# Norm statistics moved to ScalarE, and three buffers for the products with C, in a gated graph network followed by a Mamba block

### What is the reference?

```python
x = x + gnn(layernorm(x), adj)      # three rounds of gates
x = x + mamba_ffn(layernorm(x))

def gnn(h):                          # in_mat = out_mat = adj
    for _ in range(3):
        a = adj @ h;  av = concat([a, a])
        z = sigmoid(av @ w3.T + w3_b + h @ u3.T + u3_b)
        r = sigmoid(av @ w4.T + w4_b + h @ u3.T + u3_b)
        hv = tanh(av @ w5.T + w5_b + (r * h) @ u5.T + u5_b)
        h = (1 - z) * h + z * hv

def mamba_ffn(x):                    # 512 wide inside, 1024 channels, 16 states
    u, z = split((x @ W_fc1.T + b_fc1) @ W_in.T)
    u = silu(causal_conv4(u) + conv_b)
    dt, Bs, Cs = split(u @ W_xproj.T)
    delta = softplus(dt @ W_dt.T + b_dt)
    # per position: h = exp(delta * A) * h + delta * u * B;  y = sum over states of h * C
    y = (scan(...) + u * D) * silu(z)
    return (y @ W_out.T) @ W_fc2.T + b_fc2
```

### What was edited?

The mean and the variance of both norms are computed on ScalarE, by a copy with a running sum and a square with a running sum, instead of by VectorE's `bn_stats` and `bn_aggr`. GpSimd keeps only the power -1/2; ScalarE makes the shift of the norm too. `hc` and `hs` get three buffers, for which `uth` and `zth` share `u_sb` and some set-up tiles lie in other tiles; `dbu` stays at two. `LATE_C` shrinks from eleven steps to two, u is gated one step later, the product with `wx` is one step earlier (ScalarE reads it at the same step 17 as before), and the last output product is one step later.

```diff
-AT_STATS, AT_RSTD, AT_NORM, AT_T0, AT_ROUND, ROUND_STEPS = 0, 1, 2, 3, 5, 8
+AT_SQUARES, AT_RSTD, AT_NORM, AT_T0, AT_ROUND, ROUND_STEPS = 0, 1, 2, 3, 5, 8
-U_TAPS, U_TANH, U_GATE = 1, 2, 2
-AT_X, X_KEEP = 17, 0
+U_TAPS, U_TANH, U_GATE = 1, 2, 3
+AT_X, X_KEEP = 16, 1
-AT_OUT = (2, 2, 3, 3, 3, 3, 5, 8)
+AT_OUT = (2, 2, 3, 3, 3, 3, 5, 9)
-LATE_C = (2, 4, 6, 9, 20, 21, 23, 24, 26, 28, 31)
+LATE_C = (9, 15)
+DBU, HS, HC = 2, 3, 3
...
# ScalarE
+            def spread_of(kind, src, done):
+                act.wait_ge(totals, done)
+                fn(neg16[:, kind, :], total[:, kind, :], ACT.Copy, scale=-1.0 / (16 * D)).then_inc(neg16_done, 1)
+                act.wait_ge(neg16_done, done)
+                for b in range(GB):
+                    last = fn(h_tok[:, b, :], src[:, b, :], ACT.Square, bias=neg16[:, kind, b:b + 1],
+                              scale=1.0 / 16, accum_out=spread[:, kind, b:b + 1])
+                last.then_inc(spread_done, 1)
+                act.wait_ge(spread_done, done)
+                fn(ve[:, kind, :], spread[:, kind, :], ACT.Copy, bias=EPS).then_inc(moments, 1)
+                fn(neg[:, kind, :], total[:, kind, :], ACT.Copy, scale=-1.0 / D).then_inc(neg_done, 1)
+
             def normalise(kind, src, done):
+                act.wait_ge(neg_done, done)
+                act.wait_ge(rstd_done, done)
+                for b in range(GB):
+                    last = fn(nmr[:, kind, b:b + 1], neg[:, kind, b:b + 1], ACT.Copy, scale=rstd[:, kind, b:b + 1])
+                last.then_inc(shift_done, 1)
                 act.wait_ge(shift_done, done)
...
+                if n == AT_SQUARES:
+                    act.wait_ge(x_landed[g.par], 16 * g.half + 16)
+                    for b in range(GB):
+                        last = fn(h_tok[:, b, :], xin[:, g.par, b, :], ACT.Copy, accum_out=total[:, 0, b:b + 1])
+                    last.then_inc(totals, 1)
+                    spread_of(0, xin[:, g.par, :, :], 2 * g.n + 1)
...
                 if n == AT_X1:
-
-                    act.wait_ge(stats_done, 2 * g.n + 2)
+                    filled(GU - 2)
                     wait(act, x1_saved, 16 * g.n)
-                    fn(x1[:, :, :].rearrange("p b d -> p (b d)"),
-                       gb[:, :, :].rearrange("p a w -> p (a w)"), ACT.Copy).then_inc(gnn_read, 1)
+                    fn(x1[:, 0, :], gb[:, 0, :], ACT.Copy, accum_out=total[:, 1, 0:1]).then_inc(gnn_read, 1)
+                    fn(x1[:, 1, :], gb[:, 1, :], ACT.Copy, accum_out=total[:, 1, 1:2]).then_inc(totals, 1)
+                    spread_of(1, gb, 2 * g.n + 2)
...
-                    fn(uth[:, :, :], pb[:, :, :], ACT.Tanh, scale=0.5).then_inc(u_tanh, 1)
+                    fn(u_sb[:, :, :], pb[:, :, :], ACT.Tanh, scale=0.5).then_inc(u_tanh, 1)
...
-                    fn(zth[:, :, :], z_bank(p), ACT.Tanh, scale=0.5).then_inc(z_tanh, 1)
+                    fn(u_sb[:, :, :], z_bank(p), ACT.Tanh, scale=0.5).then_inc(z_tanh, 1)
# VectorE
-            def norm_stats(kind, src, done):
...
-                    last = nc.vector.bn_stats(stats[:, b, :], src[:, b, :])
...
-                    last = nc.vector.bn_aggr(mv[:, kind, b, :], stats[:, b, :])
...
-                    last = nc.vector.tensor_scalar(ve[:, kind, b:b + 1], mv[:, kind, b, 1:2], EPS, None, ALU.add)
...
-            def reused(steps, k, g):
-
-                before = steps[k - 2] - (STEPS if k < 2 else 0)
-                wait(dve, summed, STEPS * g.n + before + 1)
+            def reused(steps, slots, n, g):
+
+                back, k = divmod(steps.index(n) - slots, len(steps))
+                wait(dve, summed, STEPS * (g.n + back) + steps[k] + 1)
# GpSimd
             def rstd_of(kind, done):
                 pool.wait_ge(moments, done)
-                tt(neg[:, kind, :], mv[:, kind, :, 0], mone[:, :], ALU.mult).then_inc(neg_done, 1)
                 tt(rstd[:, kind, :], ve[:, kind, :], mhalf[:, :], ALU.pow).then_inc(rstd_done, 1)
-                pool.wait_ge(neg_done, done)
-                pool.wait_ge(rstd_done, done)
-                tt(nmr[:, kind, :], neg[:, kind, :], rstd[:, kind, :], ALU.mult).then_inc(shift_done, 1)
```

More of the change, by code:

```diff
@@ L67, with dbu_slot, hs_slot, hc_slot @@
 ON_POOL = tuple(n for n in range(STEPS) if n not in ON_DVE)
-LATE_C = (2, 4, 6, 9, 20, 21, 23, 24, 26, 28, 31)
+LATE_C = (9, 15)
 N_DVE, N_POOL = len(ON_DVE), len(ON_POOL)
+DBU, HS, HC = 2, 3, 3
+def dbu_slot(g, n):
+    return (STEPS * g.n + n) % DBU
+def hs_slot(g, n):
+    return (N_POOL * g.n + ON_POOL.index(n)) % HS
+def hc_slot(g, n):
+    return (N_DVE * g.n + ON_DVE.index(n)) % HC
 COLS = {}
@@ L136, in build @@
         mhalf = sb("mhalf", [P, GB])
-        mone = sb("mone", [P, GB])
         ones = sb("ones", [P, W], BF16)
@@ L141, in build @@
         bf2 = sb("bf2", [96, D], BF16)
-        bfc2_row = sb("bfc2_row", [1, D])
-        mid0 = sb("mid0", [P, 2 * W], BF16)
         xin = sb("xin", [P, 2, GB, D])
-        stats = sb("stats", [P, GB, 6])
-        mv = sb("mv", [P, 2, GB, 2])
+        total = sb("total", [P, 2, GB])
+        neg = sb("neg", [P, 2, GB])
+        neg16 = sb("neg16", [P, 2, GB])
+        spread = sb("spread", [P, 2, GB])
         ve = sb("ve", [P, 2, GB])
         rstd = sb("rstd", [P, 2, GB])
-        neg = sb("neg", [P, 2, GB])
         nmr = sb("nmr", [P, 2, GB])
@@ L161, in build @@
         u_sb = sb("u_sb", [P, 2, W])
-        uth = sb("uth", [P, 2, W])
-        zth = sb("zth", [P, 2, W])
         u2 = sb("u2", [P, 2, C, W])
@@ L174, in build @@
         du4 = sb("du4", [P, 2, CQ * R, W])
-        dbu = sb("dbu", [P, 2, R, W])
-        hc = sb("hc", [P, 2, R, W])
-        hs = sb("hs", [P, 2, R, W])
+        dbu = sb("dbu", [P, DBU, R, W])
+        hc = sb("hc", [P, HC, R, W])
+        hs = sb("hs", [P, HS, R, W])
         dA = ps("dA", [P, 2, R, W])
@@ L190, in build @@
         gate_raw = sz2[:, :, :, :].rearrange("p a c w -> p (a c) w")
+        bfc2_row = hc[0:1, 0, 0, :]
+        mid0 = u2[:, 0, 0, :].bitcast(BF16)
         convb_row = hs[0:1, :, :, :].rearrange("p a r w -> p (a r w)")[:, 0:DI]
@@ L208, in build @@
         out_stored = sem("out_stored")
-        stats_done = sem("stats_done")
-        aggregated = sem("aggregated")
+        totals = sem("totals")
+        neg16_done = sem("neg16_done")
+        spread_done = sem("spread_done")
         moments = sem("moments")
@@ L275, in build @@
             (u5h[:, :, :], u5T.rearrange("(k p) n -> p k n", p=P)),
-            (bfc2_row[:, :], bfc2), (convb_row, convb), (wdt[:, :], wdtT),
+            (bfc2_row, bfc2), (convb_row, convb), (wdt[:, :], wdtT),
             (wx[:, :, :], wxT.rearrange("(k p) n -> p k n", p=P))]
@@ L285, in build @@
         N_RAW_OUT = 16 * len(OUT_LOADS)
-        N_CONST = 8
+        N_CONST = 7
         N_PREP = 15
@@ L389, in body @@
                 if pr:
-                    wait(sp_eng, gnn_read, GU * pr.n + GU - 1)
+                    wait(sp_eng, totals, 2 * pr.n + 2)
                     wait(sp_eng, out_stored, 16 * pr.n - 16)
@@ L612, in state_sum @@
                     pe.wait_ge(hc_done, N_DVE * g.n + k + 1)
-                    src = hc[:, k % 2, :, :]
+                    src = hc[:, hc_slot(g, m), :, :]
                 else:
@@ L616, in state_sum @@
                     pe.wait_ge(hs_done, N_POOL * g.n + k + 1)
-                    src = hs[:, k % 2, :, :]
+                    src = hs[:, hs_slot(g, m), :, :]
                 for r in range(R):
@@ L673, in _ @@
             act.wait_ge(s_const, N_CONST)
-            fn(bf2[0:1, :], bfc2_row[:, :], ACT.Copy).then_inc(s_hi, 1)
+            fn(bf2[0:1, :], bfc2_row, ACT.Copy).then_inc(s_hi, 1)
             act.wait_ge(s_rest, 1)
@@ L721, in gate @@
                     return last
+                if n == AT_SQUARES:
[4 more added lines that the diff above has]
+                    spread_of(0, xin[:, g.par, :, :], 2 * g.n + 1)
                 if n == AT_NORM:
-                    act.wait_ge(x_landed[g.par], 16 * g.half + 16)
                     normalise(0, xin[:, g.par, :, :], 2 * g.n + 1)
@@ L872, in _ @@
             dve.wait_ge(s_hi, 1)
-            tt(rest[0:1, 0:D], bfc2_row[:, :], bf2[0:1, :], ALU.subtract).then_inc(s_rest, 1)
+            tt(rest[0:1, 0:D], bfc2_row, bf2[0:1, :], ALU.subtract).then_inc(s_rest, 1)
             dve.wait_ge(s_mid, 1)
@@ L895, in split_cu @@
                        ALU.subtract).then_inc(s_lo, 1)
-            def norm_stats(kind, src, done):
-                wait(dve, normed, done - 2)
-                for b in range(GB):
-                    last = nc.vector.bn_stats(stats[:, b, :], src[:, b, :])
[L901 to L904, removed]
-                    last = nc.vector.bn_aggr(mv[:, kind, b, :], stats[:, b, :])
-                last.then_inc(aggregated, 1)
-                dve.wait_ge(aggregated, done)
-                for b in range(GB):
-                    last = nc.vector.tensor_scalar(ve[:, kind, b:b + 1], mv[:, kind, b, 1:2], EPS, None, ALU.add)
```

(29 more changed lines are left out.)

### Where does the old version spend its time?

How to read it: one execution, slowest core, us unless ns; L and a number is a source line. 1 busy time by engine, 2 the same in 40 slices (tenths; PEclk the granted TensorE clock), 3 DMA queues, 4 the chain that set the end, 5 groups by cost and what they waited for, 6 DMA issues and landing times.

```text
span 4158.1 us, 60062 instructions
## 1 busy us (share of the span) xinstructions
PE 3588.1 (86%) x21344; PEld 2442.6 (59%) x21344; DVE 3631.7 (87%) x3013; ACT 2700.5 (65%) x6083; POOL 3668.7 (88%) x1868
## 2 busy tenths in 40 slices
PE   6788888989888989888898988898988889888864
PEld 3666555666555666655566665566666556666531
DVE  2179999999999999899999989999998999998988
ACT  2366676666666766666666666666666766666664
POOL 0089999999999999999999999999999999998998
PEclk9999999999999999999999999999999999998976
DMA  2044344343444344334434344434443443434442
GB/s 102 13 104 102 96 108 107 86 114 89 110 105 108 84 105 110 99 98 106 106 86 115 90 109 105 109 83 105 106 104 96 108 107 84 115 90 107 105 107 56
DMA packets 404300, 409.30 MB, mean 98 GB/s; under 512 B 42237, under 2 KB 390654, under 8 KB 403488
## 3 DMA queue, kind: packets, MB, share of 16 engines
q1 hardware_dynamic: 404000, 405.48, 38.4%
HBM read 320.38 MB, written 76.55 MB: 95 GB/s over the span
## 4 chain that ended last, share of the span: by engine, by line
PE 42%; DVE 24%; ACT 17%; POOL 9%; issue 8%; DMA 0%; DVEq 0%; SPq 0%; POOLq 0%; ACTq 0%
PE gb L461 13%; DVE dA L974 8%; PE pb L556 7%; ACT dA L813 7%; DVE hs L974 6%; POOL dbu L1054 6%; PE yp L619 5%; DVE hc L984 5%; PE yp L633 4%; PE pb L529 3%; PE pb L579 3%; POOL hs L1071 3%; PE pb L591 2%; PE gb L491 1%; ACT du L793 1%
## 5 line engine op out<-in xcount | busy, mean ns | idle before, releaser
L1054 POOL TENSOR_TENSOR dbu<-du,bc 128x1024 f32<-128x1024 f32 x1024 | 2407.6, 2360 | 231.0 <-DVE hs L974 195.6
L813 ACT ACTIVATE dA<-d,par 128x256 f32<-128x256 f32 x4096 | 1706.1, 466 | 699.3 <-DVE hc L984 502.8
L974 DVE TENSOR_TENSOR_SCAN dA<-dA,dbu 128x1024 f32<-128x1024 f32 x640 | 1462.7, 2286 | 56.3 <-POOL dbu L1054 54.3
L974 DVE TENSOR_TENSOR_SCAN hs<-dA,dbu 128x1024 f32<-128x1024 f32 x384 | 876.7, 2283 | 81.1 <-PE yp L619 55.4
L1071 POOL TENSOR_TENSOR hs<-hs,bc 128x1024 f32<-128x1024 f32 x384 | 906.4, 2360 | 1.1 <-DVE hs L974 1.1
L984 DVE TENSOR_TENSOR hc<-dA,bc 128x1024 f32<-128x1024 f32 x640 | 782.3, 1222 | 17.9 <-PE yp L619 1.3
L529 PE MATMUL pb<-xnT,win 128*128 128x256 f32 x1536 | 451.4, 427 | 172.3 <-ACT xnT L757 168.1
L556 PE MATMUL pb<-u_sb,cw 128*128 128x256 f32 (+3 forms) x2048 | 488.2, 385 | 28.2 <-ACT u_sb L764 26.6
L529 PEld LDWEIGHTS pb<-xnT,win 128*128 128x128 f32 x1536 | 299.4, 213 | 286.2 <-ACT xnT L757 182.1
L556 PEld LDWEIGHTS pb<-u_sb,cw 128*128 128x128 f32 x2048 | 377.3, 193 | 121.9 <-ACT u_sb L764 65.4
L619 PE MATMUL yp<-hc,ksum 128*32 128x256 f32 x5120 | 417.8, 399 | 15.9 <-DVE hc L984 15.9
(11 more groups left out here) (143 smaller groups left out, 4573.6 us busy)
## 6 DMA issues: line engine op xcount, KB each, us to landing
du<-du_rows SPq DMA_DIRECT2D x1024, 128.0 KB, 3.2
d<-d_rows SPq DMA_DIRECT2D x1024, 128.0 KB, 2.8
bc<-bc_rows SPq DMA_DIRECT2D x256, 128.0 KB, 2.9
d_rows<-delta SPq DMA_DIRECT2D x32, 768.0 KB, 3.8
du_rows<-du SPq DMA_DIRECT2D x32, 768.0 KB, 6.5
xin<-in_x SPq DMA_DIRECT2D x32, 256.0 KB, 7.1
x1b<-x SPq DMA_DIRECT2D x32, 256.0 KB, 2.3
du_rows<-du SPq DMA_DIRECT2D x32, 256.0 KB, 2.1
```

The source lines that it names most:

```text
L813: last = fn(dA[:, n % 2, r, :], d4[:, qt % 2, c % CQ * R + r, :], ACT.Exp, scale=col("alog", n * R + r))
L974: nc.vector.tensor_tensor_scan(dst, a, dbu[:, n % 2, :, :].rearrange("p s w -> p (s w)"), 0.0, ALU.mult, ALU.add).then_inc(scanned, 1)
L1054: tt(dbu[:, n % 2, :, :], du4[:, qt % 2, c % CQ * R:c % CQ * R + R, :], bc[:, g.par, 0, q, :].unsqueeze(1).to_broadcast([P, R, W]), ALU.mu ...
```

### How long did it take before?

| | |
|---|---|
| time, median of 3 | 4162.7 us (4159.7 to 4163.16) |
| profiled execution | 4160.17 us, span 4158.1 us |
| TensorE busy | 3588.1 us (86%) |
| VectorE busy | 3631.7 us (87%) |
| ScalarE busy | 2700.5 us (65%) |
| GpSimd busy | 3668.7 us (88%) |
| mean granted TensorE clock | 0.932 of full speed |

### Did it help?

Change in run time: +0.46%.

The changed kernel takes 4181.8 us (4172.02 to 4185.9, 5 runs) against 4162.03 us: a ratio of 1.0046, 95% interval 1.0035 to 1.0058. It is slower by 0.46%, outside the range of the prediction. The profiled execution took 4172.02 us, span 4170.0 us, so what the trace shows is the quickest of the five runs.

A forecast was written before the change was run, and what follows sets the result against it. No engine alone was taken to bound a body; the chain of waits changes hands. Of at most 2.5 + 1.9 + 1.4 = 5.8 us a body, 2.5 were counted, 80 us in all: 4083 us, range 4020 to 4165.

The forecast's parts named there:

- the new work falls into ScalarE's holes: ScalarE: some 6 us a body of added work fits its waits for VectorE's statistics (3.6 us) and u's products (about 5).
- The gain of 1.9 us from the third buffer: VectorE: a third buffer of the scan's output removes its wait for the state sums, 51.2 us or 1.9 a body.
- 1.4 us from the later gate of u: VectorE: gating u one step later removes its wait for the tanh, 37.6 us or 1.4 us a body.
- The discount of one half for TensorE's stretch: TensorE holds about half of a body, where a lighter VectorE only waits longer; less than half of 5.8 us counted.
- 5.8 us a body: Whole body: most that statistics off VectorE, third buffer and later gate could save, 2.5 + 1.9 + 1.4; 186 us in 32.
- VectorE's 2.5 us a body: VectorE: both norms' statistics and the small operations behind them, taken off it, 67.8 us in 27.25 bodies.
- the first half of a body to TensorE and ScalarE and the second to VectorE and GpSimd: Chain of waits in a 122.6 us body: mostly through these engine pairs, in its first and second half.
- The way to the other side that was named: ScalarE's statistics and handshakes miss the holes, delaying decays and GpSimd: 4 us stalls against 2 saved, 4225 us; slower 0.21.

### Why was the prediction wrong?

**The main cause.** The prediction was 4083 us (4020 to 4165), a gain of 80 us; the kernel took 4181.8 us, a loss of 20. Nearly all of the loss is the move of the norm statistics from VectorE to ScalarE: with the statistics put back on VectorE and all the rest of the change kept, the kernel took 4163.6 us (4157.5 to 4170.5), against 4181.8 us (4172.0 to 4185.9) with them on ScalarE and 4162.0 us before. So the move costs 18 us, and the rest of the change, three buffers and new step constants ("places"), came to nothing. The statistics stand at two places that pace a body on either engine: the head (from the copy `xnT` of the normalised x1, with which TensorE starts the next group, to the first of the output products of y) and the tail (from the last update of the hidden state to the next `xnT`). With the statistics left out altogether the kernel took 4111.5 us, so they cost 52 us on VectorE and 70 us on ScalarE. Taking them off VectorE did free the 52 us; putting them on ScalarE took that and 18 us more.

**The step that failed: the new work falls into ScalarE's holes.** The prediction let about 6 us of new work a body vanish in ScalarE's waits for the products of u (133.9 us between 560 and 3900 us, 4.9 a body) and for VectorE's statistics (97.4 us). The size of the work was right: ScalarE's busy time rose by 157 us, 4.9 us a body. But a sum over 81 waits was taken for room at the place of the statistics. It is three holes, at three copies of u (ScalarE takes the products of u out for TensorE's convolution), and the one at step 0, where the first norm's statistics went, is the smallest. ScalarE in the kernel before, three copies of one body (timeline, with the wait before each in brackets):

```profile
2077.81 0.60 ACT L764 ACTIVATE u_sb<-pb 128x512 f32<-128x512 f32 x1 [0.83 <-PE pb L531]
...
2094.00 0.60 ACT L764 ACTIVATE u_sb<-pb 128x512 f32<-128x512 f32 x1 [2.91 <-PE pb L531]
...
2112.16 0.60 ACT L764 ACTIVATE u_sb<-pb 128x512 f32<-128x512 f32 x1 [1.59 <-PE pb L531]
```

The statistics take 2.5 us there (from the first pass at 2084.77 to the start of the copy behind them at 2087.27 in the changed kernel), and the first pass waits 0.20 us for the load of x, all of it in a hole of 0.83 us: 1.9 us too much. What stands behind them in ScalarE's order is delayed on two ways at once:

```profile
2084.77 0.42 ACT L758 ACTIVATE h_tok<-xin 128x256 f32<-128x256 f32 x1 [0.20 <-DMA xin<-in_x]
...
2087.27 0.58 ACT L801 ACTIVATE u_sb<-pb 128x512 f32<-128x512 f32 x1
2087.75 3.25 ACT L850 ACTIVATE dA<-d,par 128x256 f32<-128x256 f32 x8
```

The copy of u comes 1.9 us later, and TensorE's convolution starts 7.38 us behind the copy `xnT` instead of 5.77; and the decay of the scan's step 2 comes later, so that VectorE, 1.19 us ahead without its statistics, waits 0.91 us for it:

```profile
2089.44 2.30 DVE L989 TENSOR_TENSOR_SCAN dA<-dA,dbu 128x1024 f32<-128x1024 f32 x1 [0.91 <-ACT dA L850]
```

Undoing one way alone does not help: with the copy of u put ahead of the statistics the convolution started at 5.69 us again, but VectorE's last gate of y, for which the output products wait, came at 13.02 us instead of 12.39, and the kernel still took 4177.0 us. With the other way alone eased, one product on VectorE put behind that gate, it took 4177.2 us. Both together, with the statistics on ScalarE, were not tried. In the tail the hole was there (ScalarE's copy of x1 waited 97.4 us for VectorE), but the squares behind the copy hold up the tanh for the gate z, for which VectorE now waits 48.0 us (16.6 before, and 16.6 with the statistics back on VectorE). By medians over the bodies the tail takes 16.43 us with the statistics on ScalarE, 16.28 with them on VectorE and 15.65 without; the head takes 13.64, 13.52 and 12.33 us.

How far this adds up: by the mean of all 31 bodies one takes 122.52 us in the changed kernel, 122.44 with the statistics back on VectorE and 120.82 without statistics. Against the last the changed kernel's trace loses 53 us in the bodies and 6.6 us until the first normalised x1 (at 132.7 us instead of 126.0), which is what the spans differ by (4170.0 and 4109.8 us); 70 us lie between the medians of the runs. Against the one with the statistics on VectorE it loses 2.6 us in the bodies and 3.0 us until the first normalised x1 (129.6 us there), the 5.6 us by which these two spans differ. The rest of the 18 us is not to be found in these two traces: the first is of a run of 4172.0 us, under its kernel's median of 4181.8, the second of one of 4166.4 us, over its kernel's median of 4163.6. A second pair shows it better. With one product with C put behind the gate of y in both, 4177.2 us stand against 4154.2, and the traces differ by 16 us in the bodies and 3.6 us until the first normalised x1.

**The gain of 1.9 us from the third buffer and of 1.4 us from the later gate of u: right as waits, wrong as time.** Both waits went, and the kernel with buffers and places but without the move took what it took before (4163.6 us). VectorE waited elsewhere instead: in that kernel, between 560 and 3900 us, its scans into `dA` waited 60.5 us for decays and its product with the reset gate 96.7 us for a tanh (none and 48.5 us before; us in total, times, longest):

```profile
DVE tr L933 <- ACT gb L733: 96.7, 55, 2.4
...
DVE dA L986 <- ACT dA L826: 60.5, 27, 3.8
```

The new places put the product with C of step 2 (1.22 us) ahead of the last gate of y on VectorE, for which TensorE waits ahead of the output products: the head grew by 1.2 us (13.52 instead of 12.32). The new places won 1.27 us back behind it, between the head and the end of the second round (62.24 us instead of 63.51), where TensorE's idle time fell from 1.23 to 0.24 us: a draw. With that one product put behind the gate again and the statistics on VectorE, the head was as short as before (12.46 us) and the kernel took 4154.2 us, 0.16% under before; most of that gain went in round 3, where the granted clock fell to 0.59 and eight products took 2.08 us instead of 1.16.

**The discount of one half for TensorE's stretch was right in kind and too small.** The prediction counted 2.5 of 5.8 us a body. Behind the head TensorE's instructions in their order fill two rounds: 62.24 us in each of the six kernels with the new places, 63.47 to 63.51 us in the three with the old, whichever engine made the statistics. So what counts lies in the head, the third round or the tail. Of VectorE's 2.5 us a body that was 1.6 (the 52 us between the kernels with its statistics and without), if nothing else takes their place there; of the waits for buffers and gates it was nothing. The prediction also gave the first half of a body to TensorE and ScalarE and the second to VectorE and GpSimd. Counted from the copy `xnT` that reading does not hold: the chain before runs through VectorE and GpSimd from 27 to 52 us, in the first half, and TensorE is busy in the same stretch. Two paths of nearly one length lie side by side there, and the chain names one of them.

**The way to the other side that was named was the one that came**, in the sign, not in the size: new stalls from ScalarE's handshakes, with 4225 us for 4 us of them a body. Decays were held up, as named (VectorE's scans into `dA` waited 104.8 us for them, 60.5 with the statistics back on VectorE); GpSimd's waits for the moments of the norms, the second's being the one named, came to 11.5 us only; and TensorE's wait for the copy of u was not named. With the statistics moved alone, two buffers and old places, the loss was larger than named: 4270.2 us. There TensorE was idle for 2.58 us ahead of the convolution and then ran it at a granted clock of 0.58 (3.44 us instead of 1.97); in round 3 the clock was at 0.55, too. With the new places the break is 1.6 us and the clock 1.00 in most bodies; with the statistics on ScalarE the new places were worth 84 us, of which the lower clock in the head and in round 3 is the larger part. The prediction had no term for the clock.

### What carries over to other kernels?

A total of waits says nothing of where they lie: before work is moved into an engine's idle time, look up the wait at the very place in its order where the work will stand, and what stands next behind it. In a pipeline in which each engine runs in order, work that is moved off a busy engine gains only if the engine that takes it has nothing urgent behind it; here the same 0.5 us passes stood ahead of the copy that TensorE waits for, and ahead of the decay that VectorE waits for. A gain on one brake of two that lie side by side shows little until the other is off, so an experiment that undoes one of them and finds no difference does not acquit it: here the head took 13.64 us with both, 13.52 and 13.66 us with one of them undone, and 12.46 us without either.

The Trainium skill, "Perfetto Trace Analysis", section Identifying the Most-Contended Engine, advises to work first on the engine with the highest occupancy. GpSimd (88%) and VectorE (87%) had that here, and it holds in part: leaving the statistics out, which relieves VectorE and by a little GpSimd, gave 1.3% (4111.5 us against 4163.6), but the occupancy of VectorE did not tell which of its idle and busy stretches TensorE waits for.

### What did the runs show of the hardware that was not expected?

A running sum on ScalarE is an instruction of its own behind the pass: 0.19 us for `ACTIVATION_READ_ACCUMULATOR`, behind a pass over 128x256 of 0.41 to 0.50 us. Eight of them come to 1.5 us in a body, part of it beside the next pass, which starts 0.1 us behind the start of the read; a small operation on 128x2 took 0.2 us. VectorE made the same statistics of the first norm in 1.2 us, ScalarE in 2.5 us.

The granted clock moves whole microseconds about. Identical products of TensorE, behind the same instructions and the same break of 0.79 us, took 2.08 us at a granted clock of 0.59 in one kernel, in each of 27 bodies, and 1.16 us at 1.00 in 25 of 27 bodies of another whose head was 1.06 us longer. What made the clock fall there is not shown; a gain upstream can come back as a slower stretch downstream.

The clock differs between runs of one kernel as well. With the new places and the statistics on VectorE five of ten runs took 4157 to 4161 us at a mean granted clock of 0.943, and five 4166 to 4171 us at 0.921 to 0.923.
